# Graph attention on one core: decays spread over partitions by TensorE instead of by DMA, and five buffers for V

### What is the reference?

```python
# N_NODES = 50000, 12500 edges, D = 256, H = 4 heads, HD = 64
Q = concat([h_n[src], h_e]) @ Wq_w + Wq_b
K, V = split(concat([h_n[dst], h_e]) @ Wkv_w + Wkv_b)
scores = sum(Q * K, axis=-1) / sqrt(HD)                 # per edge and head
m = segment_max(scores, src)
ex = exp(scores - m[src])
attn = ex / segment_sum(ex, src)[src]
out = segment_sum(attn[:, :, None] * V, src)            # per node, 256 wide
out = out @ Wo_w + Wo_b
h = layernorm(h_n + out)
h = layernorm(h + gelu(h @ ffn1_w + ffn1_b) @ ffn2_w + ffn2_b)
x = layernorm(x + h)
```

### What does the change do?

The decays are cut on ScalarE and VectorE into three bf16 pieces whose sum is the decay, and stored as `fade_rows` (4 heads x 3 pieces x 12,544). They are read back once as 12 rows. For each group and each half of the 256 columns, one matmul against a constant 12 x 128 matrix of zeros and ones adds the three pieces and spreads the head's decay over its 64 partitions; ScalarE copies the result from PSUM to SBUF, where the scan reads it. The four broadcasting loads per group are gone. V has five buffers instead of three. The reads of the shares and decays are cut in two: the first four groups, and the rest.

```diff
+PIECES = 3
+EARLY = 4
+AHEAD = 5
-    fade_rows = nc.dram_tensor("fade_rows", (HEADS, E_PAD), F32).ap()
+    fade_rows = nc.dram_tensor("fade_rows", (HEADS, PIECES, E_PAD), BF16).ap()
...
-        vt = sb("vt", [P, 3, J, D])
+        vt = sb("vt", [P, AHEAD, J, D])
-        fade_b = sb("fade_b", [P, 3, KD, GE])
+        fade_all = sb("fade_all", [HEADS * PIECES, E_PAD], BF16)
+        spread = sb("spread", [HEADS * PIECES, KD, 2, HD], BF16)
+        fade_sb = sb("fade_sb", [P, 2, KD, GE])
...
@@ sync
-            def load_fade(g):
-                c, n = g % AHEAD, columns_of(g) * P
-                if g >= AHEAD:
-                    sp.wait_ge(g_num, KD * (g - AHEAD) + KD)
-                for h in range(HEADS):
-                    half = h % 2 * HD
-                    sp.dma_start(fade_b[half:half + HD, c, h // 2, 0:n],
-                                 fade_rows[h, g * GE:g * GE + n].partition_broadcast(HD)).then_inc(g_f[c], 16)
...
             sp.dma_start(share_rows.rearrange("(p t) h -> p t h", t=T), share[:]).then_inc(t_out, 16)
+            sp.wait_ge(t_out, 16)
+            sp.dma_start(a_all[:, 0:EARLY * J, :],
+                         share_rows[0:early, :].rearrange("(t p) h -> p t h", p=P)).then_inc(t_share[0], 16)
+            sp.wait_ge(t_a, 5)
             sp.wait_ge(t_v, DONE_FADE)
-            sp.dma_start(fade_rows.rearrange("h (p t) -> p h t", t=T), fade[:]).then_inc(t_out, 16)
-            sp.wait_ge(t_out, 32)
-            sp.dma_start(a_all[:], share_rows.rearrange("(t p) h -> p t h", p=P)).then_inc(t_share, 16)
-            for g in range(AHEAD):
-                load_fade(g)
+            for c, tile in enumerate((fade_1, fade_2, fade_3)):
+                sp.dma_start(fade_rows[:, c, :].rearrange("h (p t) -> p h t", t=T), tile[:]).then_inc(t_out, 16)
+            sp.wait_ge(t_out, 64)
+            sp.dma_start(fade_all[:, 0:early],
+                         fade_rows[:, :, 0:early].rearrange("h c n -> (h c) n")).then_inc(t_fade[0], 16)
+            sp.dma_start(a_all[:, EARLY * J:T, :],
+                         share_rows[early:E_PAD, :].rearrange("(t p) h -> p t h", p=P)).then_inc(t_share[1], 16)
+            sp.dma_start(fade_all[:, early:E_PAD],
+                         fade_rows[:, :, early:E_PAD].rearrange("h c n -> (h c) n")).then_inc(t_fade[1], 16)
             for g in range(NGE):
                 if g >= 1 and g + AHEAD - 1 < NGE:
                     load_v(g + AHEAD - 1)
-                    load_fade(g + AHEAD - 1)
...
@@ tensor
+            def fades(g):
+                n = columns_of(g) * P
+                if g in (0, EARLY):
+                    pe.wait_ge(t_fade[min(g, 1)], 16)
+                for m in range(KD):
+                    if g >= 1:
+                        pe.wait_ge(g_fs, KD * (g - 1) + m + 1)
+                    pe.matmul(p_fd[m][:, 0:n], spread[:, m, :, :].rearrange("p a d -> p (a d)"),
+                              fade_all[:, g * GE:g * GE + n], start=True, stop=True).then_inc(g_f, 1)
...
             turn(0)
+            pe.wait_ge(t_v, DONE_DEN)
+            pe.wait_ge(t_spread, 3)
+            fades(0)
             for g in range(NGE):
                 if g + 1 < NGE:
                     turn(g + 1)
+                    fades(g + 1)
                 project(g)
...
@@ scalar
+            act.wait_ge(t_v, FADE)
+            act.activation(fade_1[:], fade[:], ACT.Copy).then_inc(t_a, 1)
+            act.wait_ge(t_v, LEFT)
+            act.activation(fade_2[:], left[:], ACT.Copy).then_inc(t_a, 1)
+            for g in range(NGE):
+                u, n = g % 2, columns_of(g) * P
+                for m in range(KD):
+                    act.wait_ge(g_f, KD * g + m + 1)
+                    if g >= 2:
+                        act.wait_ge(g_num, KD * (g - 2) + m + 1)
+                    act.activation(fade_sb[:, u, m, 0:n], p_fd[m][:, 0:n], ACT.Copy).then_inc(g_fs, 1)
...
@@ vector
+            dve.wait_ge(t_a, 4)
+            dve.tensor_tensor(left[:], fade[:], fade_1[:], ALU.subtract).then_inc(t_v, 1)
+            dve.wait_ge(t_a, 5)
+            dve.wait_ge(t_v, LEFT)
+            dve.tensor_tensor(fade_3[:], left[:], fade_2[:], ALU.subtract).then_inc(t_v, 1)
...
-                dve.wait_ge(g_f[c], 16 * HEADS * (g // AHEAD + 1))
+                dve.wait_ge(g_fs, KD * g + m + 1)
...
-                dve.tensor_tensor_scan(num[:, u, m, 0:n], fade_b[:, c, m, 0:n], p_w[u][m][:, 0:n],
+                dve.tensor_tensor_scan(num[:, u, m, 0:n], fade_sb[:, u, m, 0:n], p_w[u][m][:, 0:n],
```

More of the change, by code:

```diff
@@ L814, in attend_stage @@
         lane_d = sb("lane_d", [HEADS, P + 1])
-        vt = sb("vt", [P, 3, J, D])
+        vt = sb("vt", [P, AHEAD, J, D])
         a_all = sb("a_all", [P, T, HEADS])
-        fade_b = sb("fade_b", [P, 3, KD, GE])
+        fade_1 = sb("fade_1", [P, HEADS, T], BF16)
+        fade_2 = sb("fade_2", [P, HEADS, T], BF16)
+        fade_3 = sb("fade_3", [P, HEADS, T], BF16)
+        left = sb("left", [P, HEADS, T])
+        fade_all = sb("fade_all", [HEADS * PIECES, E_PAD], BF16)
+        ones_b = sb("ones_b", [HEADS * PIECES, KD, 2, HD], BF16)
+        spread = sb("spread", [HEADS * PIECES, KD, 2, HD], BF16)
+        fade_sb = sb("fade_sb", [P, 2, KD, GE])
         wv = sb("wv", [P, 2, J, D])
@@ L820, in attend_stage @@
         y = sb("y", [P, 2, J, D])
-        p_lane = pb("p_lane")
+        p_fd = [pb(f"p_fd{m}") for m in range(KD)]
+        p_lane = p_fd[0]
         p_w = [[pb(f"p_w{u}{m}") for m in range(KD)] for u in range(2)]
@@ L830, in attend_stage @@
         t_out = sem("t_out")
-        t_share = sem("t_share")
-        g_v = [sem(f"g_v{i}") for i in range(3)]
-        g_f = [sem(f"g_f{i}") for i in range(3)]
+        t_share = [sem(f"t_share{i}") for i in range(2)]
+        t_fade = [sem(f"t_fade{i}") for i in range(2)]
+        t_spread = sem("t_spread")
+        g_v = [sem(f"g_v{i}") for i in range(AHEAD)]
+        g_f = sem("g_f")
+        g_fs = sem("g_fs")
         g_wv = sem("g_wv")
@@ L840, in attend_stage @@
         block = ctx.enter_context(nc.Block())
-        AHEAD = 3
-        ENDS_M, LANE_M, LANE_F, FALLS, ENDS_D, LANE_D, DONE_SHARE, DONE_FADE = 8, 10, 12, 17, 19, 20, 25, 26
+        ENDS_M, LANE_M, LANE_F, FALLS, ENDS_D, LANE_D, DONE_DEN = 8, 10, 12, 17, 19, 20, 21
+        DONE_SHARE, FADE, LEFT, DONE_FADE = 25, 26, 27, 28
         def y_count(g):
@@ L871, in _ @@
                 load_v(g)
+            early = EARLY * GE
             sp.wait_ge(t_v, DONE_SHARE)
             sp.dma_start(share_rows.rearrange("(p t) h -> p t h", t=T), share[:]).then_inc(t_out, 16)
+            sp.wait_ge(t_out, 16)
+            sp.dma_start(a_all[:, 0:EARLY * J, :],
+                         share_rows[0:early, :].rearrange("(t p) h -> p t h", p=P)).then_inc(t_share[0], 16)
+            sp.wait_ge(t_a, 5)
             sp.wait_ge(t_v, DONE_FADE)
-            sp.dma_start(fade_rows.rearrange("h (p t) -> p h t", t=T), fade[:]).then_inc(t_out, 16)
-            sp.wait_ge(t_out, 32)
-            sp.dma_start(a_all[:], share_rows.rearrange("(t p) h -> p t h", p=P)).then_inc(t_share, 16)
-            for g in range(AHEAD):
-                load_fade(g)
+            for c, tile in enumerate((fade_1, fade_2, fade_3)):
[7 more added lines that the diff above has]
+                         fade_rows[:, :, early:E_PAD].rearrange("h c n -> (h c) n")).then_inc(t_fade[1], 16)
             for g in range(NGE):
@@ L895, in _ @@
             pool.memset(lane_d[:], 0.0).then_inc(t_zero, 1)
+            pool.memset(ones_b[:], 1.0).then_inc(t_spread, 1)
+            pool.wait_ge(t_spread, 1)
+            pool.affine_select(out=spread[:], in_=ones_b[:], compare_op=ALU.is_ge, fill=0.0, base=0,
+                               pattern=[[-2 * PIECES, KD], [-PIECES, 2], [0, HD]],
+                               channel_multiplier=1).then_inc(t_spread, 1)
+            pool.wait_ge(t_spread, 2)
+            pool.affine_select(out=spread[:], in_=spread[:], compare_op=ALU.is_ge, fill=0.0, base=PIECES - 1,
+                               pattern=[[2 * PIECES, KD], [PIECES, 2], [0, HD]],
+                               channel_multiplier=-1).then_inc(t_spread, 1)
             for g in range(NGE):
@@ L898, in _ @@
                 pool.wait_ge(g_v[c], 16 * (g // AHEAD + 1))
-                if g == 0:
-                    pool.wait_ge(t_share, 16)
+                if g in (0, EARLY):
+                    pool.wait_ge(t_share[min(g, 1)], 16)
                 if g >= 2:
@@ L1019, in _ @@
             dve.tensor_tensor(fade[:], fade[:], over[:], ALU.mult).then_inc(t_v, 1)
+            dve.wait_ge(t_a, 4)
[3 more added lines that the diff above has]
+            dve.tensor_tensor(fade_3[:], left[:], fade_2[:], ALU.subtract).then_inc(t_v, 1)
             def sums(g, m):
-                c, u, n = g % AHEAD, g % 2, columns_of(g) * P
-                dve.wait_ge(g_f[c], 16 * HEADS * (g // AHEAD + 1))
+                u, n = g % 2, columns_of(g) * P
```

(1 more changed line is left out.)

### What did one profiled run look like?

One profiled execution on the slowest core, in us unless ns is written; L12 is line 12 of the kernel. 1 busy time (PEld: TensorE's weight loads), 2 busy tenths in 40 slices (PEclk: granted clock), 3 DMA queues, 4 the chain that ended last, 5 costly groups with the idle time before them and its releaser, 6 DMA issues. The chain is left out here.

```text
span 3254.1 us, 61902 instructions
## 1 busy us (share of the span) xinstructions
PE 3061.4 (94%) x19277; PEld 2722.3 (84%) x19277; DVE 2332.0 (72%) x6659; ACT 1715.2 (53%) x3029; POOL 1680.2 (52%) x1128
## 2 busy tenths in 40 slices
PE   6999999937589999999999999999999999999996
PEld 3888888836479989999989999899989898999996
DVE  7566666544367777777777777777777777777776
ACT  1232223200046666666666666666666666666665
POOL 4455454312255555655555565555555565555552
PEclk8999999968789999999999999999999999999998
DMA  3333333167501111111111111111111111111111
GB/s 102 111 116 109 109 110 109 55 127 210 168 24 47 45 56 45 56 45 54 46 44 56 45 56 44 56 43 47 53 44 56 44 56 45 49 50 44 56 44 42
DMA packets 161483, 221.20 MB, mean 68 GB/s; under 512 B 64672, under 2 KB 114274, under 8 KB 161392
## 3 DMA queue, kind: packets, MB, share of 16 engines
q1 hardware_dynamic: 128464, 169.69, 18.2%
q0 software_dynamic: 32928, 50.34, 5.3%
HBM read 181.82 MB, written 77.82 MB: 80 GB/s over the span
## 5 line engine op out<-in xcount | busy, mean ns | idle before, releaser
L1316 ACT ACTIVATE p_a<-p_a,b_c 128x512 f32<-128x512 f32 (+1 forms) x784 | 512.6, 654 | 727.3 <-PE p_a L1249 714.7
L1363 DVE TENSOR_TENSOR a_lo<-p_a,a_hi 128x512 fp32r<-128x512 f32 (+1 forms) x784 | 537.8, 686 | 437.7 <-ACT a_hi L1322 412.4
L1263 PE MATMUL p_f<-w_hi,a_hi 128*128 128x256 f32 x3136 | 789.5, 284 | 6.4 <-DVE t_sb L1374 0.8
L1265 PE MATMUL p_f<-w_lo,a_hi 128*128 128x256 f32 x3136 | 781.9, 282 | 0.0
L1198 POOL DMA_INDIRECT z<-attn_rows,slot x392 | 397.5, 1014 | 462.4 <-ACT z L1307 340.6
L1263 PEld LDWEIGHTS p_f<-w_hi,a_hi 128*128 128x128 f32 x3136 | 590.1, 188 | 47.9 <-issue 15.8
L1244 PE MATMUL p_a<-h_hi,w_hi 128*128 128x512 f32 x1568 | 619.2, 395 | 0.7 <-ACT h_hi L1351 0.7
L1245 PE MATMUL p_a<-h_hi,w_lo 128*128 128x512 f32 x1568 | 614.4, 392 | 0.0
L1265 PEld LDWEIGHTS p_f<-w_lo,a_hi 128*128 128x128 f32 x3136 | 589.3, 188 | 28.1
L1208 POOL TENSOR_TENSOR x<-xt,be_r 128x1024 f32<-128x1024 f32 x98 | 235.7, 2405 | 528.2 <-DVE r L1478 528.2
L1268 PE MATMUL p_f<-w_hi,a_lo 128*128 128x256 f32 x3136 | 506.2, 284 | 0.0
(11 more groups left out here) (183 smaller groups left out, 5065.0 us busy)
## 6 DMA issues: line engine op xcount, KB each, us to landing
xt<-in_x_dram SPq DMA_DIRECT2D x97, 512.0 KB, 4.2
out_dram<-o SPq DMA_DIRECT2D x97, 512.0 KB, 4.7
got<-in_edge_attr_dram SPq DMA_DIRECT2D x24, 512.0 KB, 3.9
vt<-edge_rows SPq DMA_DIRECT2D x24, 512.0 KB, 5.7
fade_b<-fade_rows SPq DMA_DIRECT2D x96, 128.0 KB, 4.7
attn_rows<-y SPq DMA_DIRECT2D x24, 512.0 KB, 3.7
z<-attn_rows,slot POOLq DMA_INDIRECT x392, 2.5
key_bc<-key_row SPq DMA_DIRECT2D x24, 256.0 KB, 3.9
```

The lines of the kernel that those rows point to most:

```text
L1263: pe.matmul(acc, tile, w2_hi[:, f, :], start=(f == 0 and j % 2 == 0), stop=False, skip_group_check=True)
L1265: pe.matmul(acc, tile, w2_lo[:, f, :], start=False, stop=False, skip_group_check=True)
L1316: act.activation(p_a[s][:, 0:n], p_a[s][:, 0:n], ACT.Gelu, bias=b1_c[:, f:f + 1]).then_inc(n_a32, 1)
L1363: dve.tensor_tensor(a_lo[:, s, 0:n], p_a[s][:, 0:n], a_hi[:, s, 0:n].bitcast(F32), ALU.subtract).then_inc(n_alo, 1)
```

### How long did it take before?

| | |
|---|---|
| median of three executions | 3259.38 us |
| profiled execution, its own time | 3255.82 us |
| span of its profile | 3254.1 us |
| busy TensorE / VectorE / ScalarE / GpSimd, whole span | 3061.4 / 2332.0 / 1715.2 / 1680.2 us |
| second stage, from the first VectorE work to the last bias addition | 660.6 to 873.3 us |
| loop over the groups, from the first multiplication by shares | 691.2 to 873.3 us |

### Did it help?

Run time went down by 1.9%.

The changed kernel takes 3199.14 us (median of four executions, 3197.32 to 3200.57), the kernel before, beside it, 3260.02 us (four, 3259.16 to 3261.66). The ratio is 0.9814, with a 95% interval of 0.980 to 0.9828: 61 us less, within 56 to 65. The profiled execution took 3198.34 us; its span is 3196.6 us against 3254.1 before.

What follows compares the result with a forecast made beforehand. TensorE was to bound the loop: 2.2 us less in each of 24.5 groups gives about 53 us, with 3 us gained at the start and about as much lost in first groups and gaps; forecast 3206 us, between 3196 and 3224.

Steps and rivals of the forecast that it cites:

- The pace: Loop over the groups: TensorE sets it, 5.0 to 5.2 us per group instead of 7.3, about 53 us over 24.5 groups.
- an estimate of 0.5: Two added bf16 matmuls of 512 columns per group: 0.5 us in all, from 0.33 us of one of 391 columns.
- The clock: TensorE in the loop: steady work keeps its clock full, where it had 0.84; a condition of 5.0 to 5.2 us per group.
- four groups of lead hide the latency of V: Loads of V in the loop: issued four groups ahead, their latency no longer holds the groups up; no size of its own.
- The bytes: DMA engines in the loop: 0.5 MB of 1.5 MB per group goes, the remaining 1.05 million bytes need about 3.6 us.
- a limit of 293 GB/s: DMA engines if never idle: 208/0.71 = 293 GB/s, from the stretch of the kernel before.
- The start: Ahead of the first scan: a smaller first read lets GpSimd begin sooner, 3 us gained after split, stores and read of decays.
- about as much: First groups of the loop: a slow clock and small gaps lose about the 3 us gained ahead of the first scan.
- The way to a slower end: Small packets and 12-partition read delay first scans, pace stays with loads of V: about 3268 us; chance of slower 0.02.

### Why was the prediction right, and where it was not?

**The pace.** Forecast was that TensorE would set it, at 5.0 to 5.2 us per group instead of 7.3, for 53 us in all. Measured: 5.06 us in the steady state, 5.14 over the whole loop with its slow start, TensorE busy 100.00 of 100 us. The loop from the first scan to the last bias addition went from 178.9 to 125.8 us, which is 53.0. The terms were right as well: transposes and projection follow each other as in the quicker groups of the kernel before, 4.5 us for both, and the two small matmuls add 0.53 us between them (0.60 us from the start of the first to the end of the second), against an estimate of 0.5. That estimate was partly luck: 0.33 us for one matmul of 391 columns, scaled to two of 512, gives 0.86 us, and the prediction named no reason for less. The pace of before, 7.3 us, is the mean of the loop; its steady pace was 7.6 us, and the loads that lie ahead of the loop make the difference.

**The clock.** Forecast was a full clock under steady work. The granted clock of the loop rose from 0.84 to 1.00, so from a mix of 1.2 and 2.4 GHz to 2.4 GHz throughout; it also was 1.00 in every other run that issued V three or four groups ahead, and 0.81 with the changed kernel cut back to two. In the kernel before, the eight transposes behind a wait of 4.4 us took 1.97 us, at a granted clock of 0.50 (755 to 757 us); where TensorE had not waited they took 1.04 us, at 1.00. The Trainium skill, "TensorE: Matmul & The Clock Gate", Part 1, section "HAM oscillation — how this bites in real kernels", describes waits for DMA in a loop that throw TensorE back to the low clock each time. The traces agree: the two kernels that waited in every ring had 0.84 and 0.81, the others 1.00.

**The main cause.** It is the lead of the loads: how many groups before its use a load is issued. The prediction had it, as "four groups of lead hide the latency of V", but beside the smaller traffic, and did not weigh the two apart. With the changed kernel's broadcasts gone but V issued only two groups ahead, the kernel took 3267.27 us, 0.2% longer than before. With the broadcasts kept and both loads issued four groups ahead, it took 3195.3 us. With nothing changed but the place of the loads in the queue, one group earlier, in the same three buffers, it took 3200.73 us. Before, a load of V took 5.6 us to arrive in a ring (load, multiplication, transposes, projection, bias addition, the next load) that carried two groups. Ten such rings in a row took 15.2 us each in the mean, or 7.6 us per group. The low clock is part of the ring and not a cause beside it: in one ring of 14.7 us transposes and projection took 6.0 us and 4.5 in a group at the full clock, so an estimated 1.5 us of that ring is the clock. The bytes did not set the pace at a DMA share of 0.71. The Trainium skill, "DMA: Bandwidth & Descriptors", section "Rules for kernel authors", says to issue a DMA early and to wait for it late so that its fixed cost overlaps with compute. These runs agree. They also show that the time of issue counts and not the number of buffers.

**The bytes.** Forecast was that the smaller traffic would need 3.6 us per group, from a limit of 293 GB/s. At a share of 0.69 of 5.06 us it needs 3.5 us. But the limit was put too low: with the broadcasts kept the engines moved 311 and 314 GB/s, and the loops took 4.98 and 4.81 us per group. Those two hold the loads of the first three or five groups ahead of the loop; a whole group of 1.57 million bytes takes an estimated 5.0 to 5.1 us at these rates. So spreading the decays by TensorE brought nothing that these runs show. With early loads the DMA engines are full when they also carry the broadcasts, but that is no longer than the 5.06 us of TensorE with 0.5 us of matmuls of the decays added. With the broadcasts kept and both loads four groups ahead the loop is 8 us shorter than the changed kernel's, its first scan comes 3.9 us later; the two medians, 3195.3 and 3199.1 us, have ratios to before whose intervals overlap (0.979 to 0.9824 and 0.980 to 0.9828), so which is quicker stays open.

**The start, the term that was mis-sized.** The prediction counted 3 us gained ahead of the first scan, which measured 3.35, but then took off "about as much" for a slow clock in the first groups and small gaps, beside 24.5 groups at 5.1 us (125.0 us). The loop took 125.8 us, so that loss was 0.9 us; against 5.06 us per group it is 1.9 us. It lies in the first groups, where eight transposes took 1.97 us instead of 1.04 and the first projection 5.18 instead of 3.72. And 24.5 x (7.30 - 5.14) = 53 holds it already. With the 3 us taken off the forecast was 3206 us; without them, it would have been 3203. Of the rest, 1.1 us came in the third stage, and 3.4 us are not in the two traces; single executions spread more than that (before: 3254.13 to 3264.59 us in 13).

**The way to a slower end** was that small packets and a read onto 12 partitions hold back the first scans, and that the pace stays with the loads of V. The first half is in the trace. Before, the first scan came 3.2 us behind the first multiplication by shares; after, 8.0 us behind it, since it waits for the decays. Three stores of pieces of 196 bytes took from 680.78 to 687.70 us, 6.9 us where the one store before took 3.5, and the read onto 12 partitions then took 2.1 us more, for which TensorE waited. So of 8.2 us gained at the first multiplication 3.35 were left at the first scan. The second half did not happen: with V issued four groups ahead no load of V held TensorE up. It does happen when the changed kernel issues V only two groups ahead, and then takes 3267.27 us.

### What carries over to other kernels?

When an engine waits for a load and the DMA engines are not full, write down the ring from one issue of the load to the next that it enables, and divide it by the groups that it carries; if that is the pace, look to the lead before the bytes. Look first at what the queue waits for just ahead of the load: here it was a store that came 17 us after the buffer was free, and moving the loads before that wait gave 59 of the 61 us, with no memory and no work added. Undo the parts of a change one at a time, since one that lightens a busy resource can be worth nothing, or less than nothing when its new work lies in the ring.

### What did the runs show of the hardware that was not expected?

- The DMA engines moved 311 to 314 GB/s over 100 us in packets of 1 and 2 KB, up to 322 in stretches of 20 us, with a share of 1.06 to 1.09. So the share of this profile can pass 1, and the rate worked out from 0.71 and 208 GB/s (293) was too low by 7%.
- The landing time of the same 512 KB load, medians from 700 to 800 us: 4.7 us at 128 GB/s, 4.7 at 208 without broadcasts, 5.8 at 209 with them, 5.6 at 272, 7.5 at 311, 9.4 at 314. It rose once the DMA engines were full, and there it differed by 1.9 us at nearly the same traffic: the 7.5 us are with loads three groups ahead, the 9.4 with four. That more loads in flight made the difference is likely and not shown.
- Taking load off the DMA engines made the kernel slower where its ring was the limit. In the two rings compared, the load arrived 0.6 us sooner, and TensorE's added matmuls and low clock cost 2.5; over ten rings each, the mean rose from 15.2 to 16.3 us.
- The read of the shares in 16-byte packets landed in 3.0 us for 2,048 of them and in 9.4 us for all 12,544.
